# First attention of a two-layer macaron block: projections as three products of rounded parts

**Profiler page.** One profiled execution on the slowest core, in us unless ns is written; L12 is line 12 of the kernel. 1 busy time (PEld: TensorE's weight loads), 2 busy tenths in 40 slices (PEclk: granted clock), 3 DMA queues, 4 the chain that ended last, 5 costly groups with the idle time before them and its releaser, 6 DMA issues.

```text
span 2485.8 us, 42729 instructions
## 1 busy us (share of the span) xinstructions
PE 1617.4 (65%) x12518; PEld 1311.2 (53%) x12518; DVE 1544.5 (62%) x5426; ACT 870.2 (35%) x1805; POOL 1130.4 (45%) x1159
## 2 busy tenths in 40 slices
PE   3886888888886874457767757750675776777100
PEld 3564777777775653346656645540454665666100
DVE  5464444445454779747767766773796677677333
ACT  2673455455434644112221217720682221212000
POOL 1341000000002337777646634417774773765576
PEclk9897899999986987678887868875898888878555
DMA  9854977777703622479989855401444997998321
GB/s 339 213 131 80 142 130 128 132 127 129 128 26 86 130 76 95 133 235 321 303 256 298 275 164 109 89 12 52 136 121 131 306 318 263 306 281 259 98 60 56
DMA packets 363822, 414.73 MB, mean 167 GB/s; under 512 B 49668, under 2 KB 298440, under 8 KB 363592
## 3 DMA queue, kind: packets, MB, share of 16 engines
q1 hardware_dynamic: 281576, 323.85, 49.5%
q0 software_dynamic: 32768, 67.17, 9.1%
q10 hardware_dynamic: 49248, 20.99, 3.4%
HBM read 237.49 MB, written 174.33 MB: 166 GB/s over the span
## 4 chain that ended last, share of the span: by engine, by line
PE 38%; DVE 23%; POOL 12%; issue 12%; ACT 5%; DMA 5%; SPq 3%; DVEq 2%; ACTq 1%; POOLq 0%
POOL yr L1061 6%; POOL slots_in L1049 5%; PE bank L924 5%; PE bank L912 5%; DVE x L998 4%; PE bank L1113 4%; PE bank L936 4%; DVE junk L788 2%; PE bank L1148 2%; PE bank L1141 2%; PE bank L1121 2%; DVE yg L1035 2%; DVE score L1018 2%; DVE score L1302 2%; DVEq L850 1%
## 5 line engine op out<-in xcount | busy, mean ns | idle before, releaser
L1061 POOL DMA_INDIRECT yr<-slots_out,row x512 | 485.1, 948 | 397.2 <-issue 146.4
L1049 POOL DMA_INDIRECT slots_in<-xn_all,into x512 | 499.3, 975 | 247.5 <-issue 175.0
L912 PE MATMUL bank<-ident,xg 128*128 128x128 f32 x1152 | 198.7, 329 | 229.1 <-DVE half_T L1011 142.5
L912 PEld LDWEIGHTS bank<-ident,xg 128*128 128x128 f32 x1152 | 157.6, 168 | 252.7 <-issue 212.2
L1302 DVE SCALAR_TENSOR_TENSOR score<-score,causal 128x384 f32<-128x384 f32 x256 | 140.7, 590 | 237.9 <-ACT score L1204 237.8
L998 DVE SCALAR_TENSOR_TENSOR x<-yr,gate,x 128x128 f32<-128x128 f32 x512 | 180.2, 352 | 161.6 <-DMA yr<-slots_out,row 145.8
L1035 DVE COPY yg<-bank 128x512 f32<-128x512 f32 x288 | 184.3, 682 | 153.6 <-PE bank L936 137.7
L959 ACT ACTIVATE half_T<-bank 128x512 f32<-128x512 f32 x144 | 86.0, 597 | 547.1 <-PE bank L912 365.8
L1292 POOL TENSOR_TENSOR qk_parts<-qk_rest,qk_parts 128x512 bf16<-128x512 f32 x32 | 36.3, 1156 | 428.6 <-ACT qk_parts L1234 428.6
L1113 PE MATMUL bank<-v,score 128*128 128x65 f32 x1536 | 205.7, 286 | 14.9 <-DVE y_tok L1320 9.3
L1113 PEld LDWEIGHTS bank<-v,score 128*128 128x128 f32 x1536 | 194.1, 203 | 23.9 <-DVE score L1302 10.9
(11 more groups left out here) (191 smaller groups left out, 3144.4 us busy)
## 6 DMA issues: line engine op xcount, KB each, us to landing
xg<-slots_in SPq DMA_DIRECT2D x144, 512.0 KB
slots_out<-yg SPq DMA_DIRECT2D x144, 512.0 KB
spread<-roots SPq DMA_DIRECT2D x32, 1024.0 KB, 8.6
slots_in<-fill SPq DMA_DIRECT2D x16, 1536.0 KB, 5.4
slots_in<-fill SPq DMA_DIRECT2D x6, 3072.0 KB, 26.6
wd<-in_moe_experts ACTq DMA_DIRECT2D x576, 32.0 KB
wd<-in_moe_experts SPq DMA_DIRECT2D x576, 32.0 KB
bounce<-qk_parts SPq DMA_DIRECT2D x32, 384.0 KB, 3.0
```

What stands on the lines that cost most here:

```text
L912: last = nc.tensor.transpose(bank[j // QUAD][:, (j % QUAD) * P:(j % QUAD + 1) * P], xg[:, G % 4, j * D:(j + 1) * D], ident[:])
L1049: nc.gpsimd.indirect_dma_start(slots_in, bass.IndirectOffsetOnAxis(into8[:, half, at:at + 1], 0), xn_all[:, own_tiles(r) + t, :], None).th ...
L1061: nc.gpsimd.indirect_dma_start(yr[:, R % 3, k, :], None, slots_out[half], bass.IndirectOffsetOnAxis(row8[:, half, at:at + 1], 0))\
```

**Starting point.**

- median time, three runs: 2489.69 us
- time of the profiled execution, and its span: 2487.82 us, 2485.8 us
- PE busy over the span: 1617.4 us (65%)
- DVE, ACT, POOL busy: 1544.5, 870.2, 1130.4 us
- the first attention in the trace: from about 210 to about 690 us
- stretch 220 to 280 us: PE busy 46.00 of 60 us, granted clock 0.68, DMA share 0.99
- stretch 400 to 460 us (two batches): PE busy 52.44 of 60 us, DVE 30.82, ACT 30.92, granted clock 0.97, DMA share 0.77

**Reference program.**

```python
x = x + 0.5 * _L0_ffn_ref(_layernorm(x), ...)
x = x + _L0_attn_ref(_layernorm(x), Wq, Wk, Wv, Wo)
x = x + 0.5 * _L0_ffn_ref(_layernorm(x), ...)
...

def _L0_attn_ref(hidden_states, Wq, Wk, Wv, Wo):
    q = (hidden_states @ Wq.T).reshape(b, l, 16, 16).transpose(0, 2, 1, 3)
    k = (hidden_states @ Wk.T).reshape(b, l, 16, 16).transpose(0, 2, 1, 3)
    v = (hidden_states @ Wv.T).reshape(b, l, 16, 64).transpose(0, 2, 1, 3)
    qf, kf = taylor_exp(q), taylor_exp(k)      # [1, x/2, x*x/(4*sqrt(2))]
    # chunks of 128 tokens, causal inside a chunk, state S and z carried on
    ...
    yi = num / (den[..., None] + EPS)
    return y @ Wo.T
```

**Modification.** The three weight matrices lie in one tensor `a0_w`. At the start of the stage ScalarE rounds it to fp32r (`a0_upper`) and VectorE takes the rest (`a0_lower`). ScalarE's copy of each batch's turned tokens now rounds to fp32r (`hb_upper`), and VectorE takes the tokens' rest from the same bank (`hb_lower`, in step 1 of each batch). Each projection is the sum of three fp32r products: upper by upper, upper by lower, lower by upper. `project` waits for the lower part.

```diff
--- before.py
+++ after.py
@@ -51,6 +51,7 @@
 PAIRS0 = H0 // 2
 DUOS0 = PAIRS0 // 2
 V0W = E0 + 1
+PROJ0 = H0 * (2 * F0 + E0)
 
 
 PRODUCTS = [(i, j) for i in range(3) for j in range(3 - i)]
@@ -214,8 +215,7 @@
 
         space, within = region()
         with space:
-            a0_wq, a0_wk = within("a0_wq", [P, H0 * F0]), within("a0_wk", [P, H0 * F0])
-            a0_wv = within("a0_wv", [P, H0 * E0])
+            a0_w = within("a0_w", [P, PROJ0])
             a0_wo = within("a0_wo", [P, PAIRS0, D])
         pick1 = sb("pick1", [P, HALF_TILES, EXPERTS])
 
@@ -225,6 +225,9 @@
             half_T = within("half_T", [P, HALF_TILES * P])
             mask1 = within("mask1", [P, HALF_TILES, EXPERTS], BF16)
             junk1 = within("junk1", [P, 4, EXPERTS])
+        space, within = region()
+        with space:
+            a0_upper, a0_lower = within("a0_upper", [P, PROJ0], F32R), within("a0_lower", [P, PROJ0], F32R)
         hnT = sb("hnT", [P, TILES * P])
 
         score1 = sb("score1", [P, HALF_TILES, EXPERTS])
@@ -240,7 +243,7 @@
 
         space, at = region()
         with space:
-            hb_T = at("hb_T", [P, 2, SEQ])
+            hb_upper, hb_lower = at("hb_upper", [P, 2, SEQ], F32R), at("hb_lower", [P, 2, SEQ], F32R)
             qk_parts = at("qk_parts", [P, 2, 3, 2 * SEQ], BF16)
             qk_rest = at("qk_rest", [P, 2, 2 * SEQ])
             q_rows = at("q_rows", [ROWS, 2, H0, SEQ], BF16)
@@ -301,7 +304,7 @@
         M0 = stage_sems("moe0", "xn turned hnT hnlower logits logit sigmoid picked rooted weights wT wTcopy "
                                 "stored0 stored1 stored2 stored3 load0 load1 load2 load3 gates0 gates1 gates2 gates3 "
                                 "wupper wlower up gated squared hupper plower vlower down oT oturned added")
-        A0 = stage_sems("attn0", "xn turned hb qproj kproj first rest second third bounced stacked vproj v scored squared masked weighed den rec "
+        A0 = stage_sems("attn0", "xn turned hb hblower wupper qproj kproj first rest second third bounced stacked vproj v scored squared masked weighed den rec "
                                 "normed yturned yT projected added")
         A1 = stage_sems("attn1", "xn turned hb product weights qk first rest second third bounced stacked0 stacked1 vp v scored least exp tp pt "
                                 "weighed yT turned2 added vset")
@@ -317,7 +320,8 @@
 
         consts = [(ident[:], a["ident"]), (moe0_router[:], a["moe0_router"]), (moe0_bias[:], a["moe0_bias"].partition_broadcast(P)),
                   (moe1_router[:], a["moe1_router"]), (moe1_bias[:], a["moe1_bias"].partition_broadcast(P)),
-                  (a0_wq[:], a["a0_wq"]), (a0_wk[:], a["a0_wk"]), (a0_wv[:], a["a0_wv"]),
+                  (a0_w[:, 0:H0 * F0], a["a0_wq"]), (a0_w[:, H0 * F0:2 * H0 * F0], a["a0_wk"]),
+                  (a0_w[:, 2 * H0 * F0:], a["a0_wv"]),
                   (a0_wo[:], a["a0_wo"].rearrange("(c p) d -> p c d", p=P)), (causal[:], a["causal"]),
                   (a1_u[:], a["a1_u"]), (a1_v[:], a["a1_v"]), (a1_block[:], a["a1_block"]), (a1_bqk[:], a["a1_bqk"]),
                   (a1_bv[:], a["a1_bv"].partition_broadcast(P)),
@@ -1129,17 +1133,23 @@
                 last.then_inc(s["turned"], 1)
 
             def project(nb):
-                pe.wait_ge(s["hb"], nb + 1)
-                for w, dst, done in ((a0_wq, left, "qproj"), (a0_wk, right, "kproj")):
+                pe.wait_ge(s["hblower"], nb + 1)
+                for k, (dst, done) in enumerate(((left, "qproj"), (right, "kproj"))):
                     for g in range(2):
-                        last = nc.tensor.matmul(dst[:, g * SEQ:(g + 1) * SEQ], w[:, g * P:(g + 1) * P], hb_T[:, nb % 2, :],
-                                                start=True, stop=True)
+                        own = slice(k * H0 * F0 + g * P, k * H0 * F0 + (g + 1) * P)
+                        products = ((a0_upper, hb_upper), (a0_upper, hb_lower), (a0_lower, hb_upper))
+                        for n, (w, hb) in enumerate(products):
+                            last = nc.tensor.matmul(dst[:, g * SEQ:(g + 1) * SEQ], w[:, own], hb[:, nb % 2, :],
+                                                    start=(n == 0), stop=(n == 2))
                     last.then_inc(s[done], 1)
 
             def values(nb, k):
                 jt, c = k // 2, k % 2
-                nc.tensor.matmul((right, left)[c][:], hb_T[:, nb % 2, jt * P:(jt + 1) * P], a0_wv[:, c * 512:(c + 1) * 512],
-                                 start=True, stop=True).then_inc(s["vproj"], 1)
+                own = slice(2 * H0 * F0 + c * 512, 2 * H0 * F0 + (c + 1) * 512)
+                for n, (hb, w) in enumerate(((hb_upper, a0_upper), (hb_lower, a0_upper), (hb_upper, a0_lower))):
+                    last = nc.tensor.matmul((right, left)[c][:], hb[:, nb % 2, jt * P:(jt + 1) * P], w[:, own],
+                                            start=(n == 0), stop=(n == 2))
+                last.then_inc(s["vproj"], 1)
 
             def output(b):
                 pe.wait_ge(s["yT"], b * DUOS0 + DUOS0)
@@ -1220,7 +1230,7 @@
             def copy_turned(nb):
                 act.wait_ge(s["turned"], nb + 1)
                 after(act, s["vproj"], 4 * nb - 4)
-                nc.scalar.activation(hb_T[:, nb % 2, :], right[:, 0:SEQ], ACT.Copy).then_inc(s["hb"], 1)
+                nc.scalar.activation(hb_upper[:, nb % 2, :], right[:, 0:SEQ], ACT.Copy).then_inc(s["hb"], 1)
 
             def first_parts(nb):
                 after(act, s["bounced"], 32 * nb)
@@ -1240,6 +1250,7 @@
                 src = (right, left)[c][:].rearrange("p (h e) -> p h e", e=E0)
                 nc.scalar.activation(v0[:, nb % 2, jt, 8 * c:8 * c + 8, 0:E0], src, ACT.Copy).then_inc(s["v"], 1)
 
+            nc.scalar.activation(a0_upper[:], a0_w[:], ACT.Copy).then_inc(s["wupper"], 1)
             for nb in (b0, b0 + 1):
                 copy_turned(nb)
                 first_parts(nb)
@@ -1321,6 +1332,11 @@
                                         rec0[:, p % 2, :].unsqueeze(2).broadcast_to([P, 4, E0]), ALU.mult)\
                     .then_inc(s["normed"], 1)
 
+            def lower_tokens(nb):
+                dve.wait_ge(s["hb"], nb + 1)
+                nc.vector.tensor_tensor(hb_lower[:, nb % 2, :], right[:, 0:SEQ], hb_upper[:, nb % 2, :], ALU.subtract)\
+                    .then_inc(s["hblower"], 1)
+
             def add(b):
                 dve.wait_ge(s["projected"], b + 1)
                 xb = x[:, 2 * b:2 * b + 2, :]
@@ -1334,7 +1350,11 @@
             c.link(nc.vector.memset(v0[:, :, :, :, E0:V0W], 1.0))
             norm_tokens(dve, s, b0)
             norm_tokens(dve, s, b0 + 1)
+            dve.wait_ge(s["wupper"], 1)
+            c.link(nc.vector.tensor_tensor(a0_lower[:], a0_w[:], a0_upper[:], ALU.subtract))
+            lower_tokens(b0)
             split_rest(b0)
+            lower_tokens(b0 + 1)
             split_rest(b0 + 1)
             norm_tokens(dve, s, b0 + 2)
             for e in range(2):
@@ -1350,6 +1370,8 @@
                         divide(b, p - 1)
                     elif b > b0:
                         divide(b - 1, PAIRS0 - 1)
+                    if p == 1 and b + 2 < b1:
+                        lower_tokens(b + 2)
                     if p == 2 and b > b0:
                         add(b - 1)
                     if p == 3 and b + 2 < b1:
```

**Estimate beforehand.** TensorE with short waits was taken to bound the first attention. A gain of 19 us less 2.4 us at the start and second batch, about 16.5 us net, gave 2473 us, range 2463 to 2484.

**After the run.** New time over old: 1.0104, so slower.

The changed kernel takes 2512.14 us (median of 10 runs, 2496.3 to 2521.3) against 2486.42 us for the kernel before (10 runs, 2479.97 to 2492.45). The ratio is 1.0104 with a 95% interval of 1.0081 to 1.0127: about 26 us slower. The profiled execution took 2521.3 us (span 2519.2); it is the slowest of the ten, 33 us longer than the profiled one of before, so what the trace shows is somewhat more than the median lost.

A forecast was written before the change was run, and what follows sets the result against it.

The forecast's parts named there:

- the 14 batches it counted: First attention, without its first two batches, where stacking transfers hold the stage: 1.37 us gained a batch, 19 us in all.
- What bounds the stage: First attention: TensorE with short waits sets the end, busy 52.44 of 60 us for two batches; projection savings shorten the step.
- The price of the products: Per batch: each of four values products gains 0.24 us, q and k together 0.41 (1.79 to 1.38); 1.37 us in all.
- The start: Before the first projection: splitting weights (2.1 us) and tokens (0.41), less about 0.9 gained in that projection; loses 1.5 to 2 us.
- VectorE's work per batch: Step 1 of each batch: a 0.41 us subtraction from PSUM, hidden behind TensorE's output product of the batch before.
- The way to end slower: Attention: denser matmuls and gaps lower granted clock 0.97 to 0.92, costing some 19 us, hence 2492; slower in all 0.04.

**Why the prediction was wrong.**

The prediction gave 2473 us, 2463 to 2484, a gain of 16.5 us, with a chance of 0.04 for slower; 2512.14 us was measured, a loss of 25.7. The step that failed first is that the sum let the granted clock of the 14 batches it counted stay as it was: it priced the products and VectorE's work and had no term for the clock, whose loss stood only as a rival.

**The main cause.** The three fp32r products are lighter than the fp32 product that they replace, and with both the q and k products and the values products so lightened TensorE's clock, once it had fallen to 1.2 GHz, stayed there for 17 to 27 us in six of the batches. Over 440 us of the first attention the granted clock went from 0.95 to 0.85, the time at half clock from 41 to 134 us. With a fourth product added to each group of three, which nobody would need for the result, the clock was 0.96 again and the kernel took 2489.3 us, 23 less. With the fp32 products put back and all else of the change kept it took 2487.06 us, a ratio of 1.0002 to the kernel before. A fourth product adds time as well as work, and an idle wait of the same length in its place was not tried; that it is the work that counts rests on falls that began at the same place, below.

**How the clock stays down.** In each of its ten short falls among the batches the kernel before runs one whole fp32 values product (0.7 to 1.1 us after the clock fell), and the clock is back after 3.4 us. One such place in its chain of waits; the clock fell at 415.20:

```profile
416.27 1.71 PE bank L1141 x2
...
418.61 1.40 PE bank L1113 x12
```

The last row is at full speed again (twelve of the products that weigh v with the scores, in 1.40 us). In the changed kernel three fp32r products stand in for that one. Here the clock fell at 398.45, the three take 1.28 us, and the weighing behind them runs at half speed, and so do the next ones:

```profile
401.50 1.28 PE bank L1150 x3
...
403.44 2.56 PE bank L1117 x12
406.00 1.39 PE bank L1150 x3
...
412.82 2.56 PE bank L1117 x12
415.38 5.38 PE bank L1158 x32
...
424.11 1.34 PE bank L1117 x12
```

It ends in the 32 products of the output, at about 419 us, and all six long falls end there.

Three products do not always fail to bring the clock back, so the place of the fall matters too. In the seven short falls of the changed kernel they began 0.5 to 2.6 us after the clock fell, in four of the long ones 2.8 to 3.3 us after, and in the other two within 0.1 us of the fall. At this last place the number of products can be compared. In the changed kernel a fall began at 326.77 and lasted 17.1 us:

```profile
326.86 1.25 PE bank L1150 x3
...
328.77 2.56 PE bank L1117 x12
```

With a fourth product in the values of the changed kernel and nothing else, which took 2484.3 us, twelve falls began within 0.1 us of the values products, and each lasted 3.4 us. One of them began at 412.40:

```profile
412.43 1.63 PE bank L1151 x4
...
414.73 1.92 PE bank L1117 x12
...
417.97 1.35 PE bank L1117 x12
```

(With three products for q and k and fp32 values, the four falls at this place lasted 3.4 us twice and 6.8 us twice.) So there the lighter group itself made the difference. At 2.8 to 3.3 us after the fall no kernel with heavier products had a fall, so for those four the lighter products and the shifted place are not told apart.

That activity raises the clock is what the Trainium skill says ("TensorE: Matmul & The Clock Gate", section "What's actually happening"): the throttled state is the default, and activity releases it. The trace agrees in that the clock came back during dense products. It does not bear out that any busy stretch brings it back: the clock stayed at half through 18 us in which TensorE was busy for 17.98, and here the measurement decides.

**What bounds the stage.** The prediction held that TensorE with short waits sets the end of the stage, so that what a projection saves the step saves. That failed even where no long fall came. A batch with a short fall takes 29.8 to 30.8 us after the change, where before it mostly took 30.8 with one and 29.8 without. In five of the eight kernels measured most batches lie at 30.6 to 30.8 us and hold one fall. With the values alone by three products TensorE was busy for 378.57 of 440 us instead of 385.81, had a fall of 3.4 us in every batch but the last two, and its batches took 30.7 us. The 7.2 us that TensorE saved shortened nothing (449.2 us from the first addition to the last, 449.1 before): its clock was at half for 48 us instead of 41, and it idled for 61.4 of the 440 us instead of 54.2. There the falls start 30.72 us apart, thirteen in a row, and the batches are 30.64 to 30.73 us long; in the changed kernel the long falls at 360.9, 398.5 and 436.0 start 37.5 us apart, with batches of 37.4. Falls and batches run in step; why they settle at these lengths was not shown.

**The price of the products** was too good. Three fp32r products of 512 columns were put at 0.69 us against 0.93, a gain of 0.24. At full clock in the changed kernel they take this:

```profile
536.79 0.70 PE bank L1150 x3
...
539.17 0.77 PE bank L1150 x3
```

Before, the same two places of a batch took 0.86 and 0.93 us (at 454.08 and 456.62 us), so the gain is 0.16. The step that failed is that a price from the middle of a dense run of such products was used for three that stand alone. The twelve products for q and k were put at 1.38 us against 1.79; they are issued over 1.50 us (523.47 to 524.97). That makes 4 x 0.16 + 0.29 = 0.93 us a batch instead of 1.37, and over the 14 batches counted 13 us instead of 19, which would have been the most. None of it showed in the time: with three products for q and k alone the kernel took 2484.36 us (ratio 0.9994), with three for the values alone 2487.88 (1.0014).

**The start** was right up to the end of the first projection: a loss of 1.5 to 2 us was forecast, and it is 1.5. The lower part of the weights took 1.76 us (2.1 estimated) and the first projection 2.95 us instead of 3.79 (a gain of 0.84, 0.9 estimated):

```profile
211.06 1.76 DVE a_lower L1354
...
213.32 2.95 PE bank L1142 x12
```

From the end of the last addition to x ahead of the stage (204.47 us after, 205.47 before) to the end of the first projection it is 11.8 us, where it was 10.3. It did not last: from the same point to the stage's first addition to x it is 77.6 us, where it was 80.5. What wins the 2.9 us was not looked into.

**VectorE's work per batch** was held to be hidden behind the output product, and no cost of it shows: with that work kept and the fp32 products put back, the ratio was 1.0002 (0.9983 to 1.0022).

**The way to end slower** was named (a lower granted clock, 2492 us) but its size and its chance were misjudged. It assumed a fall of the granted clock from 0.97 to 0.92; over 340 to 460 us it went from 0.96 to 0.73, over the 440 us from 0.95 to 0.85. All ways to end slower together were given 4 in 100, and the 2492 us worked out for this one lie only 0.1% above the 2489.69 us that the prediction started from. In the traced execution the six batches with long falls cost 40 us, which a gain of 13 could not cover. The trace of before had falls of 3.4 us in the stage's values steps, each with an fp32 values product in it, the very work that the change makes lighter; that should have weighed more.

**What to carry to other kernels.**

Where TensorE falls to half clock now and then in a stage, look at which products run when the clock comes back, before making them cheaper: here two kernels with less matmul work, by three and by two products in place of one of fp32, were slower than the one they came from, and adding a product that the result does not need made one 23 us faster. Read the granted clock of the stage in fine windows first, and price a saving at both levels of the clock. When removing half of a change cures a loss, test the other half too: here three products in either half alone were harmless (2484.36 and 2487.88 us), and only both together cost 26 us.

**What was not expected of the hardware.**

- Falls of the clock in one kernel and stage have very different lengths: 3.4 us and 17 to 27 us in the changed kernel, in batches with the same instructions. Two that came at nearly the same place of a batch differ so: the fall at 398.45 us came 12.9 us after the addition to x at 385.55 and lasted until 419; the one at 473.54 came 13.1 us after the addition at 460.42 and was over at 477. Whether these 0.2 us tell them apart was not tried.
- Equal half clock need not mean equal time: with two products in each group it was 136 us (of 260 to 700 us), with three 134, yet the kernel with two took 2490.51 us and that with three 2512.14.
- A subtraction from PSUM that VectorE writes as fp32r takes what an addition from PSUM written as fp32 takes: 415 ns against 413 for 128x256.
